# A graph layer on one core: TensorE picks a fourth tile in one of every eight halves

## The chip, the cores and the metric

The kernel runs on one NeuronCore of a Trainium2 chip. What counts is the device time of one execution in microseconds (us), as the median of several runs. The engines are named as in the profile: PE (TensorE, matrix products; PEld is its loading of weights), DVE (VectorE), ACT (ScalarE), POOL (GpSimd, which here issues gathers), SP (SyncE, which here issues plain transfers). Each runs its own instruction stream in order, and they meet at semaphores.

## The reference

A graph layer over 3125 nodes of 96 features and 103125 edges (sorted by destination, 17 attributes each). All inputs are float32.

```python
h = jnp.maximum(_layernorm(x), 0.0)                 # 3125 x 96
r = jax.nn.relu(edge_attr @ W1.T + b1)              # 103125 x 96
w = r @ W2.T + b2
msg = w * h[src]
agg = jax.ops.segment_sum(msg, dst, num_segments=3125)
out = x + jax.nn.relu(h @ Ws.T + bs + agg @ Wn.T + bn)
```

## The kernel before

**Tiling.** The edges are cut into 806 tiles of 128. Four tiles are a block (202 of them), four blocks a half (16 tiles), two halves a unit (32 tiles). There are 25 whole units, 0 to 24, and a rest of two blocks. Every engine works through blocks ("turns"), each on its own piece of the work. Tiles of a half lie in `g_sb[k]` (called `gathered` in the profile), k being 0 or 1 for the first or second half of a unit.

**Where h[src] comes from.** There are three sources. (1) GpSimd issues an indirect gather per tile (line 449), 128 rows of `h_rows` by the numbers in `idx`. (2) The last `PEG = 3` tiles of each half come from TensorE: VectorE compares the source numbers with each of `NC = 25` node groups and writes 0/1 matrices (`pick`, line 877), TensorE multiplies them with three bf16 parts of h (`h_part`, line 712, 25 products per tile) into a bank of PSUM, and VectorE sums the three parts into `gathered` (line 910, `evacuate`). (3) In the second half of each odd unit from 3 on, one more tile is fetched row by row: 80 small transfers on SP's queue and 48 on ACT's (line 285) into `row_sb`, and from there into its place (`deliver`). GpSimd so issues 13, 13, 13 and 12 gathers for the four halves of two units.

**A turn of TensorE** (line 717) is one layer-1 product (line 667, of the next block, from `stackT`), four layer-2 products (line 683) and four scatter products (line 695), and after each of these eight one slot of picking products (line 712), two or three of them, 18 or 19 per turn. Float32 products run as two passes. In the last-but-two turn of a unit come two products of the output (`final`). The accumulation of tile j goes to bank `peg_bank` of two, and its first product waits until VectorE has emptied that bank (`evac_done`).

**A turn of VectorE** (line 932): evacuate a finished tile, where there is one at the start of a half; then the message (line 902: layer-2 result times gathered rows, for four tiles), the one-hot matrix for the scatter (line 917), the picks of this quarter for the next half, the addition of a scatter result (line 930), and part of the attributes' preparation (lines 797, 803). At the first turn of a half it also makes `srcx` (line 864), the source numbers as float16, from `srcb`.

**SP** issues for each half a transposing transfer `stackT<-stack`, without which layer 1 of that half can't start, and behind it in the same queue the load of the next `idx`, which first waits until the gathers of the half that used that buffer have landed (lines 338 to 344).

**Loops.** TensorE runs units 0 and 1 straight, then a loop whose body is one unit (`pe.Fori(2, UNITS)`, line 741, 23 passes). VectorE, SP and ACT run loops whose body is two units (lines 1053, 409, 602), GpSimd as well (line 461). In the body of TensorE's loop stand 290 passes of products, each with a load of weights.

Of the kernel before, what the change touches and what calls it, by code (L numbers as in the profile page):

```python
# [19 lines left out]
PEG = (3, 3)  # L20
# [3 lines left out]
UPEG = sum(PEG)  # L24
PMAX = max(PEG)
# [20 lines left out]
assert AGGW >= N + WIN and KS <= P and 0 < REST <= HALF and TILES - UNITS * UNIT * BLOCK <= HTILES - PMAX  # L46
PICKS = PMAX * TILE
# [6 lines left out]
ROW_J = HTILES - PMAX - 1  # L54
ROW_TILES = [(2 * u + 1) * HTILES + ROW_J for u in range(3, UNITS, PAIR)]
ROW_GROUPS = len(ROW_TILES)
assert UNITS % PAIR == 1 and ROW_GROUPS == UNITS // PAIR - 1 and max(b for _, b in ROW_TURNS.values()) == TILE and HTILES - PMAX - ROW_J == 1


def peg_before(u, k):  # L60

    return UPEG * u + (0 if k else -PEG[0])


def peg_slices(k):

    work = [(j, c) for j in range(PEG[k]) for c in range(NC)]
# [14 lines left out]
def peg_ends(k, q):  # L82

    return [j for j, c in peg_slices(k)[q] if c == NC - 1]


def peg_bank(k, j):
    return (j + k * PEG[0]) % BANKS


def peg_reuse(k, j):

    order = [peg_bank(a, b) for a in range(2) for b in range(PEG[a])] * 2
    at = UPEG + j + k * PEG[0]
    return next(d for d in range(1, at) if order[at - d] == order[at])


def gnn_layer(nc, x, src, src_rows, row_src, dst, attr, attr_rows, w1, w1_part, b1, w2, ws, wn, out):
# [10 lines left out]
    with ExitStack() as ctx:  # L109
# [60 lines left out]
        srcb = [sb(f"srcb{k}", [NP, PICKS], i32) for k in range(2)]  # L170
        srcx = [sb(f"srcx{k}", [NP, PICKS], fp16) for k in range(2)]
        pick = [sb(f"pick{k}", [NP, NC, PMAX, PICK_ROW], bf16) for k in range(2)]
# [63 lines left out]
        def known(i):  # L236
            return isinstance(i, int)

# [5 lines left out]
        def landed(u, s):  # L244

            if known(u) and u < 0:
                return 0
            k, q = s // HALF, s % HALF
            each = max(0, min(BLOCK, HTILES - PEG[k] - q * BLOCK))
            first = BLOCK if k == 0 else each  # L250
            if known(u) and u == UNITS:
# [7 lines left out]
        def last_slot(eng, at):  # L259

            v, a = at
            if a == 0 and not (known(v) and v == 0):
                eng.wait_ge(row_copied, 16 * v)
            else:
                eng.wait_ge(gathered[UNIT - 1], 16 * v + 16 * (2 + a))
# [30 lines left out]
        assert max(c for k in range(2) for j, c in peg_slices(k)[0]) < NC * (HALF - 1) // HALF  # L296
# [17 lines left out]
        def _(sp):  # L314
# [11 lines left out]
            def load_half(u, k, at=None, parts=(None, None), first=None):  # L326

                h = 2 * u + k
                wait_count(sp, srcx_done, h - 1)
                if not (known(u) and h == 0):  # L330
                    last_tiles = src_rows[bass.ds(h * HTILES + HTILES - PMAX, PMAX), :]
                    sp.dma_start(srcb[k][:, :], last_tiles.rearrange("t e -> (t e)").unsqueeze(0)
                                 .broadcast_to([NP, PICKS])).then_inc(srcb_in[k], 16)
# [57 lines left out]
            def pair(v):  # L391
# [8 lines left out]
                load_half(u + 1, 0, (v, 0), (None, slots[0]), first=v if rows else None)  # L400
                transpose(u + 1, 0)
                load_half(u + 1, 1, (v, 0), slots[1:3])
                transpose(u + 1, 1)
                load_half(u + 2, 0, (v, 1), slots[3:5])
                transpose(u + 2, 0)
                load_half(u + 2, 1, (v, 1), slots[5:7])
# [30 lines left out]
        def _(pool):  # L437
# [19 lines left out]
            gather(0, 1, HTILES - PEG[1])  # L457
            with pool.Fori(1, 1 + PAIR) as u:
                gather(u, 0, HTILES - PEG[0])
                gather(u, 1, HTILES - PEG[1])  # L460
            with pool.Fori(1 + PAIR, UNITS, PAIR) as u:
                gather(u, 0, HTILES - PEG[0])
                gather(u, 1, HTILES - PEG[1] - 1)
                gather(u + 1, 0, HTILES - PEG[0])
                gather(u + 1, 1, HTILES - PEG[1])
# [160 lines left out]
        def _(pe):  # L626
# [73 lines left out]
            def gather(u, s, slot):  # L700
# [4 lines left out]
                if q == 1 and slot == 0:  # L705
                    pe.wait_ge(pick_done, picks_before(2 * u + k, HALF))
                for j, c in peg_slot(k, q, slot):
                    ps = ps_g[peg_bank(k, j)]
                    if c == 0:
                        wait_count(pe, evac_done, peg_before(u, k) + j - peg_reuse(k, j) + 1)  # L710
                    at = PMAX - PEG[k] + j
                    last = mm(ps[:, 0:NPARTS * D], pick[k][:, c, at, 0:TILE],  # L712
# [4 lines left out]
            def turn(u, s, last=False):  # L717
# [3 lines left out]
                for j in range(BLOCK):  # L721
                    if not (known(u) and UNIT * u + s < 1):
                        layer2(*((u, s - 1) if s >= 1 else (u - 1, s + UNIT - 1)), j)
                    if not (early or last):
                        gather(u, s, j)
                for j in range(BLOCK):
                    if not (known(u) and UNIT * u + s < 2):
                        scatter(*((u, s - 2) if s >= 2 else (u - 1, s + UNIT - 2)), j)
                    if not (early or last):
                        gather(u, s, BLOCK + j)  # L730

            for s in range(UNIT):
# [5 lines left out]
                turn(0, s)  # L738
# [43 lines left out]
        def _(dve):  # L782
# [85 lines left out]
            def picks(u, k, q, part):  # L868

                h = 2 * u + k  # L870
                if q == 0 and part == 0:
                    wait_count(dve, peg_done, peg_before(u - 1, k) + PEG[k])
                cols = slice((PMAX - PEG[k]) * TILE, PICKS)
                c0, c1 = NC * q // HALF, NC * (q + 1) // HALF
                mid = c1 - PICKS_LATE
                for c in range(mid, c1) if part else range(c0, mid):
                    last = v.tensor_scalar(pick[k][:, c, PMAX - PEG[k]:PMAX, 0:TILE],  # L877
# [5 lines left out]
            def message(u, s, pos=None):  # L883
# [6 lines left out]
                if q == HALF - 1:  # L890
                    wait_count(dve, evac_done, peg_before(u, k) + PEG[k])
# [14 lines left out]
            def evacuate(u, k, j):  # L906

                dve.wait_ge(peg_done, peg_before(u, k) + j + 1)
                wait_count(dve, msg_done, HALF * (2 * u + k))
                v.tensor_reduce(g_sb[k][:, HTILES - PEG[k] + j, :],  # L910
                                ps_g[peg_bank(k, j)][:, 0:NPARTS * D].rearrange("p (n f) -> p f n", n=NPARTS),
# [20 lines left out]
            def turn(u, s, last=False, pos=None):  # L932
                k, q = s // HALF, s % HALF
                if pos is not None and s == 0:
                    pos = (pos[0], 0) if pos[1] else (pos[0] - 1, 1) if not known(u) or u > 1 else None
# [4 lines left out]
                before = not (known(u) and UNIT * u + s == 0)  # L940
                more = not last and not (known(u) and u == UNITS)
                eu, ek, eq = (u, k, q - 1) if q else (u, 0, HALF - 1) if k else (u - 1, 1, HALF - 1)
                if q == 0:
                    for j in peg_ends(ek, eq) if not known(eu) or 0 < 2 * eu + ek else []:
                        evacuate(eu, ek, j)
                if before:
                    message(pu, ps, pos)
                if q == 0 and more:
                    src_offsets(nu, nk)
                if before:  # L950
                    one_hot(pu, ps)
                if more:
                    picks(nu, nk, q, 0)
                if adds:
                    at = window(qu, qs)
                if more:
                    picks(nu, nk, q, 1)
                if s == CHUNK_S + 1 and not (known(u) and u == 0):
                    dve.wait_ge(chunk_done, u)
                if adds:  # L960
                    aggregate(qu, qs, at)
                if s == CHUNK_S and not (known(u) and u == 0):
                    chunk(u - 1)
                if 0 < q < HALF - 1:
                    for j in peg_ends(k, q) if not (last or known(u) and 2 * u + k == 0) else []:
                        evacuate(u, k, j)
# [80 lines left out]
            def pair(n):  # L1047
                for a in range(PAIR):
                    for s in range(UNIT):
                        turn(unit_of((n, a)), s, pos=(n, a))  # L1050

            pair(0)
            with dve.Fori(1, UNITS // PAIR) as n:
                pair(n)
            for s in range(REST):
                turn(UNITS, s, last=True, pos=(UNITS // PAIR, 0))
# [94 lines left out]
```

## Time and profile before

| what | value |
|---|---|
| median of 3 runs | 834.4 us (834.21 to 835.39) |
| the profiled execution | 833.97 us |
| its span, first to last instruction | 832.1 us |
| mean granted clock of TensorE | 0.978 |
| busy: PE, PEld | 786.0 us (94%), 713.9 us (86%) |
| busy: DVE, POOL, ACT | 78%, 75%, 28% of the span |
| gathers by GpSimd (line 449) | 632 from `h_rows`, 957 ns each |
| picking products (line 712) | 3675, 25 for each of 147 tiles |
| evacuations (line 910) | 147 of 447 ns |

Busy shares are sums over the span. The profiled execution's own time is 1.9 us over its span, and 0.4 us under the median of the runs. A product's duration in the profile includes the overlap with the next; the time between the starts of two products tells what one costs.

### The profile page before, as it was taken

The page shows a single profiled execution, that of the slowest core. Times are in us where ns is not written, and L with a number is a line of the kernel's source. Part 1 is how long each engine was busy: PE and PEld are TensorE (multiplying, and loading weights), DVE is VectorE, ACT ScalarE, POOL GpSimd, SP SyncE. Part 2 cuts the span into 40 slices and gives each one's busy share as a digit, 9 for nine tenths or more (in the row PEclk, how much of TensorE's full clock was granted, in tenths as well). Part 3 has the DMA queues.
Part 4 walks back from the last instruction along what each step waited for, and adds up shares of the span by engine and source line. Part 5 has one row for each costly group of instructions (what it writes and reads, how often), then busy time and mean ns, then how long its engine had stood idle before and what let it go on. Part 6 is the DMA issues. An engine that isn't in the chain of part 4 may idle for free.

```text
span 832.1 us, 27581 instructions
## 1 busy us (share of the span) xinstructions
PE 786.0 (94%) x7240; PEld 713.9 (86%) x7240; DVE 650.2 (78%) x2310; ACT 234.2 (28%) x376; POOL 623.8 (75%) x657
## 2 busy tenths in 40 slices
PE   1699999999999999999999999999999899999996
PEld 1599999998998899899998888898898799999996
DVE  8978877877878678688787777787777687787884
ACT  8722222222222223123222222222222122222221
POOL 7777777777777777777777777777777777777774
PEclk9699999999999999999999999999999999999997
DMA  7764344435435433534534544444353354345451
GB/s 202 147 115 103 85 101 101 94 85 119 92 85 103 106 84 85 123 84 89 123 84 86 112 95 89 103 104 89 83 123 87 85 106 103 84 102 108 93 115 32
DMA packets 161243, 83.41 MB, mean 100 GB/s; under 512 B 136750, under 2 KB 149920, under 8 KB 161166
## 3 DMA queue, kind: packets, MB, share of 16 engines
q1 hardware_dynamic: 136228, 49.46, 28.4%
q0 software_dynamic: 20736, 31.89, 17.8%
q10 hardware_dynamic: 4202, 1.36, 0.7%
q14 instruction: 70, 0.57, 0.2%
q8 instruction: 7, 0.11, 0.1%
HBM read 52.97 MB, written 2.40 MB: 67 GB/s over the span
## 4 chain that ended last, share of the span: by engine, by line
PE 36%; POOL 24%; issue 15%; DMA 10%; SPq 10%; DVE 2%; ACT 1%; POOLq 0%; DVEq 0%
POOL gathered L449 24%; PE ps_g L712 21%; PE ps_l L683 8%; SPq L285 6%; DMA gathered<-h_rows,idx 5%; PE ps_ag L695 5%; DMA stackT<-stack 4%; PE ps_l L667 2%; SPq L278 2%; SPq L366 1%; DVE msg L902 1%; DMA x_sb<-x_in 1%; ACT h_sb L512 1%; DVE pick L877 0%; DMA idx<-src_half 0%
## 5 line engine op out<-in xcount | busy, mean ns | idle before, releaser
L449 POOL DMA_INDIRECT gathered<-h_rows,idx x632 | 604.6, 957 | 192.7 <-issue 188.2
L712 PE MATMUL ps_g<-h_part,pick 125*128 125x288 bf16 x3675 | 678.3, 287 | 0.0
L712 PEld LDWEIGHTS ps_g<-h_part,pick 125*128 125x128 bf16 x3675 | 361.1, 116 | 15.0
L877 DVE TENSOR_SCALAR pick<-srcx 125x384 bf16<-125x384 f16 x1250 | 344.2, 343 | 4.1 <-issue 3.2
L683 PE MATMUL ps_l<-w_sb,relu 97*128 97x96 f32 x1616 | 292.3, 264 | 0.0
L683 PEld LDWEIGHTS ps_l<-w_sb,relu 97*128 97x128 f32 x1616 | 266.3, 193 | 21.5
L695 PEld LDWEIGHTS ps_ag<-hot,msg 128*96 128x96 f32 x1616 | 232.5, 166 | 25.3 <-DVE msg L902 3.2
L695 PE MATMUL ps_ag<-hot,msg 128*96 128x32 f32 x1616 | 226.5, 223 | 2.9 <-DVE msg L902 2.5
L527 ACT ACTIVATE relu<-ps_l 96x512 f32<-96x512 f32 x202 | 119.3, 592 | 368.6 <-PE ps_l L667 208.6
L902 DVE TENSOR_TENSOR msg<-ps_l,gathered 128x384 f32<-128x384 f32 x202 | 112.2, 555 | 99.4 <-PE ps_l L683 90.9
L495 ACT CAST stack<-nat_r 128x816 bf16<-128x816 f32 x52 | 45.6, 877 | 210.9 <-DVE nat_r L797 203.2
L667 PE MATMUL ps_l<-stackT,w_s 122*96 122x512 bf16 x202 | 78.1, 388 | 21.9 <-DMA stackT<-stack 15.9
L910 DVE TENSOR_REDUCE gathered<-ps_g 128x96 f32<-128x288 f32 x147 | 65.8, 447 | 20.4 <-issue 20.4
L917 DVE TENSOR_TENSOR hot<-local,iota_f 128x128 f32<-128x128 f32 x202 | 57.6, 285 | 6.9 <-DVE srcx L864 1.9
L667 PEld LDWEIGHTS ps_l<-stackT,w_s 122*96 122x96 bf16 x202 | 24.8, 123 | 32.1 <-issue 21.0
L490 ACT CAST stack<-nat 128x816 bf16<-128x816 f32 x52 | 45.2, 869 | 0.3 <-DMA nat<-attr_half 0.3
L930 DVE TENSOR_TENSOR aggT<-aggT,ps_ag 96x32 f32 x202 | 35.1, 174 | 2.0 <-PE ps_ag L695 1.6
L984 DVE SCALAR_TENSOR_TENSOR fin_sb<-ps_l,x_sb 125x96 f32<-125x96 f32 x25 | 6.4, 258 | 37.0 <-PE ps_l L683 34.5
L864 DVE TENSOR_SCALAR srcx<-srcb,first 125x384 f16<-125x384 int32 x50 | 22.8, 456 | 0.0
L803 DVE TENSOR_TENSOR stack<-nat_r,stack 128x272 bf16<-128x272 f32 x52 | 22.5, 432 | 0.0
L797 DVE TENSOR_TENSOR nat_r<-nat,stack 128x272 f32<-128x272 f32 x52 | 22.3, 429 | 0.0
L449 POOL DMA_INDIRECT gathered<-x_in,idx x16 | 17.5, 1093 | 5.8 <-issue 4.3
(83 smaller groups left out, 119.2 us busy)
## 6 DMA issues: line engine op xcount, KB each, us to landing
row_sb<-h_rows SPq DMA_DIRECT2D x880, 0.4 KB
gathered<-h_rows,idx POOLq DMA_INDIRECT x632
srcb<-src_rows SPq DMA_DIRECT2D x51, 187.5 KB
row_sb<-h_rows ACTq DMA_DIRECT2D x528, 0.4 KB
nat<-attr_half SPq DMA_DIRECT2D x53, 136.0 KB
out_rows<-fin_sb ACTq DMA_DIRECT2D x24, 46.9 KB
x_sb<-x_in SPq DMA_DIRECT2D x1, 1050.0 KB
idx<-src_half SPq DMA_DIRECT2D x52, 8.0 KB
```

What stands on the lines that cost most here:

```text
L285: eng.dma_start(row_sb[p:p + 1, :], h_dram[bass.ds(r, 1), :]).then_inc(rows_in, 16)
L449: pool.indirect_dma_start(g_sb[k][:, j, :], None, rows[:, :], bass.IndirectOffsetOnAxis(ap=idx_sb[k][:, j:j + 1], axis=0)).then_inc(gather ...
L495: a.copy(stack[k][:, :, 3 * ED:6 * ED].rearrange("p t (n f) -> p t n f", n=3), nat_r[:, :, :].unsqueeze(2).broadcast_to([P, HTILES, 3, ED] ...
L527: a.activation(r_sb[s % RBUFS][0:D, :], ps_l1[s % 2][0:D, :], ACT.Relu).then_inc(relu_done, 1)
L667: mm(ps_l1[s % 2][0:D, :], w1_s[:, :], stackT[k][0:KS, q * BLOCK:(q + 1) * BLOCK, :].rearrange("k t e -> k (t e)"), start=True, stop=True) ...
L683: last = mm(ps_l2[s % 2][:, j * D:(j + 1) * D], r_sb[s % RBUFS][:, j * TILE:(j + 1) * TILE], w2_sb[:, :], start=True, stop=True)
L695: last = mm(ps_ag[s % 2][0:D, 0:WIN], msg[s % 2][:, j, :], hot[s % 2][:, j, :], start=(j == 0), stop=(j == BLOCK - 1))
L712: last = mm(ps[:, 0:NPARTS * D], pick[k][:, c, at, 0:TILE], h_part[:, c].rearrange("p n f -> p (n f)"), start=(c == 0), stop=(c == NC - 1))
L877: last = v.tensor_scalar(pick[k][:, c, PMAX - PEG[k]:PMAX, 0:TILE], srcx[k][:, cols].rearrange("p (j e) -> p j e", e=TILE), float(c), None ...
L902: v.tensor_tensor(msg[s % 2][:, :, :], ps_l2[s % 2][:, 0:BLOCK * D].rearrange("p (j f) -> p j f", j=BLOCK), g_sb[k][:, q * BLOCK:(q + 1) * ...
L910: v.tensor_reduce(g_sb[k][:, HTILES - PEG[k] + j, :], ps_g[peg_bank(k, j)][:, 0:NPARTS * D].rearrange("p (n f) -> p f n", n=NPARTS), AX.X, ...
L917: v.tensor_tensor(hot[s % 2][:, :, :], local[:, bass.ds(b * BLOCK, BLOCK)].unsqueeze(2).broadcast_to([P, BLOCK, WIN]), iota_f[:, 0:WIN].un ...
```

## The change

`PEG` becomes a single number, 3, and `PEGS = (3, 4)`. In the second half of every fourth unit (4, 8, ..., 24) TensorE makes four tiles, a whole block, and GpSimd issues 12 gathers instead of 13. Six gathers move so to TensorE and VectorE. In the turns of those halves TensorE makes 25 products, and VectorE evacuates one tile per turn, after its message. VectorE's picks for them have 512 columns instead of 384; `srcb[1]` and `srcx[1]` have 512 columns in every unit.

Four units now make 25 picked tiles, and two banks are used in turn, so once in four units two tiles in a row share a bank (`SEAM = (2, 0)`: the first tile of the first half of the third unit). There the first four slots of the turn hold no picking products, its 18 stand in the last four slots, and the first of them waits for the evacuation of the tile just before it.

The position of a unit is now (n, i), i being 0 to 3. The bodies of TensorE's and VectorE's loops are four units (`quad`): units 1 to 4 stand straight, and a loop of five passes follows. GpSimd's loop and SP's have bodies of four units too; ACT's is unchanged. TensorE's loop body has 4 x 290 + 25 = 1185 passes of products, each with its load of weights.

```diff
-PEG = (3, 3)
+PEG = 3
+PEGS = (3, 4)
 BANKS = 2
...
+QUAD = 4
+QUADS = UNITS // QUAD
+QUAD_PEG = 2 * QUAD * PEG + 1
+SEAM = (2, 0)
...
+def peg(at, k):
+
+    return PEGS[1] if at[1] == QUAD - 1 and k == 1 and not (known(at[0]) and at[0] < 0) else PEG
...
-def peg_slot(k, q, slot):
-
-    part = peg_slices(k)[q]
-    return part[slot * len(part) // SLOTS:(slot + 1) * len(part) // SLOTS]
+def peg_slot(at, k, q, slot):
+
+    part, idle = peg_slices(at, k)[q], SLOTS // 2 * ((at[1], k, q) == (*SEAM, 0))
+    n = SLOTS - idle
+    return part[(slot - idle) * len(part) // n:(slot - idle + 1) * len(part) // n] if slot >= idle else []
...
+def peg_bank(at, k, j):
+
+    n, i = at
+    index = PEG * (2 * i + k) + j + (known(n) and n < 0)
+    return (index + ((i, k) >= SEAM)) % BANKS
+
+
+def peg_reuse(at, k, j):
+
+    return 1 if (at[1], k, j) == (*SEAM, 0) else BANKS
...
-            pair(0)
-            with sp.Fori(1, ROW_GROUPS) as v:
-                pair(v)
-            pair(ROW_GROUPS)
+            pair(0, 0, 0)
+            with sp.Fori(0, QUADS - 1) as n:
+                pair(PAIR * n + 1, n, PAIR)
+                pair(PAIR * n + 2, n + 1, 0)
+            pair(ROW_GROUPS, QUADS - 1, PAIR)
...
-            for s in range(UNIT):
-                turn(1, s)
-            with pe.Fori(2, UNITS) as u:
-                for s in range(UNIT):
-                    turn(u, s)
+            def quad(n):
+                for i in range(QUAD):
+                    for s in range(UNIT):
+                        turn(unit_at((n, i)), s, at=(n, i))
+
+            quad(0)
+            with pe.Fori(1, QUADS) as n:
+                quad(n)
...
+                if q and four:
+                    for j in peg_ends(at, k, q - 1):
+                        evacuate(u, at, k, j)
```

TensorE, first turn of a unit, as it stands in the loop before (line 667 layer 1, 683 layer 2, 712 picking; ISA and REGISTER_ALU rows are waits and counts):

```order
L667 MATMUL ps_l<-stackT,w_s 96x512
L674 ISA
L242 REGISTER_ALU
L683 MATMUL ps_l<-w_sb,relu 128x96
L704 ISA
L242 ISA
L712 MATMUL ps_g<-h_part,pick 128x288 x2
L683 MATMUL ps_l<-w_sb,relu 128x96
L712 MATMUL ps_g<-h_part,pick 128x288 x2
L683 MATMUL ps_l<-w_sb,relu 128x96
L712 MATMUL ps_g<-h_part,pick 128x288 x2
L683 MATMUL ps_l<-w_sb,relu 128x96
```

In the changed kernel the same turn of the loop's third unit (its lines are 712 layer 1, 728 layer 2, 740 scatter, 758 picking):

```order
L712 MATMUL ps_l<-stackT,w_s 96x512
L719 REGISTER_ALU
L728 MATMUL ps_l<-w_sb,relu 128x96
L749 ISA
L728 MATMUL ps_l<-w_sb,relu 128x96 x3
L740 MATMUL ps_ag<-hot,msg 96x32
L275 REGISTER_ALU
L758 MATMUL ps_g<-h_part,pick 128x288 x4
L740 MATMUL ps_ag<-hot,msg 96x32
L758 MATMUL ps_g<-h_part,pick 128x288 x5
L740 MATMUL ps_ag<-hot,msg 96x32
L758 MATMUL ps_g<-h_part,pick 128x288 x4
```

The picking products have left the slots behind layer 2, and a wait (the row of line 275) stands ahead of the first of them, behind one scatter product.

GpSimd, the body of its loop before, two units:

```order
L449 DMA gathered<-h_rows,idx 128x96 x13
L242 REGISTER_ALU
L449 DMA gathered<-h_rows,idx 128x96 x12
L445 ISA
L242 ISA
L449 DMA gathered<-h_rows,idx 128x96 x13
L242 REGISTER_ALU
L449 DMA gathered<-h_rows,idx 128x96 x13
L461 REGISTER_ALU
L461 COMPARE_AND_BRANCH
```

In the changed kernel the third and fourth unit of its loop's body, with what follows (a gather is now line 491):

```order
L491 DMA gathered<-h_rows,idx 128x96 x13
L275 REGISTER_ALU
L491 DMA gathered<-h_rows,idx 128x96 x12
L487 ISA
L275 ISA
L491 DMA gathered<-h_rows,idx 128x96 x13
L275 REGISTER_ALU
L491 DMA gathered<-h_rows,idx 128x96 x12
L508 REGISTER_ALU
L508 COMPARE_AND_BRANCH
```

The last half of the four units has 12 gathers, where it had 13.

## Rows read from the trace of the kernel before

**Rows 1.** The page, part 1: busy time, share of the span, instructions.
```profile
PE 786.0 (94%) x7240; PEld 713.9 (86%) x7240; DVE 650.2 (78%) x2310; ACT 234.2 (28%) x376; POOL 623.8 (75%) x657
```

**Rows 2.** All waits, longest first: total us, times, longest one.
```profile
DVE msg L902 <- PE ps_l L683: 90.9, 119, 4.4
...
DVE gathered L910 <- issue: 20.4, 10, 2.4
...
PE ps_l L667 <- DMA stackT<-stack: 15.9, 13, 3.2
...
POOL gathered L449 <- DMA idx<-src_half: 3.3, 8, 1.2
...
POOL gathered L449 <- DVE msg L902: 2.4, 8, 0.3
```

**Rows 3.** Line 449 alone: ns min/median/max, first and last start in us.
```profile
L449 POOL DMA_INDIRECT gathered<-h_rows,idx x632: 940/944/2771, 25.9 to 822.0; - x158
```

**Rows 4.** Timeline of TensorE at four starts of a half or unit: start, us, instruction.
```profile
176.25 0.38 PE L667 MATMUL ps_l<-stackT,w_s 122*96 122x512 bf16 x1
...
690.88 0.38 PE L667 MATMUL ps_l<-stackT,w_s 122*96 122x512 bf16 x1
...
752.22 0.38 PE L667 MATMUL ps_l<-stackT,w_s 122*96 122x512 bf16 x1
...
813.86 0.38 PE L667 MATMUL ps_l<-stackT,w_s 122*96 122x512 bf16 x1
```

**Rows 5.** Timeline of TensorE from a unit's start; x2, x3 are passes in a row.
```profile
404.65 0.38 PE L667 MATMUL ps_l<-stackT,w_s 122*96 122x512 bf16 x1
404.87 0.36 PE L683 MATMUL ps_l<-w_sb,relu 97*128 97x96 f32 x2
...
406.40 0.53 PE L712 MATMUL ps_g<-h_part,pick 125*128 125x288 bf16 x3
406.77 0.28 PE L695 MATMUL ps_ag<-hot,msg 128*96 128x32 f32 x2
```

**Rows 6.** Busy us of each engine in stretches, last three: PEclk, DMA share, GB/s.
```profile
core 0: us, PE busy (x) PEld busy (x) DVE busy (x) ACT busy (x) POOL busy (x), PEclk, DMA share, GB/s
30.00:120.00 90.00, 88.14 (x773) 80.45 (x774) 76.45 (x263) 28.98 (x53) 68.97 (x70) 0.92 0.56 112
...
270.40:272.60 2.20, 0.29 (x3) 0.00 (x0) 1.89 (x8) 0.28 (x1) 1.69 (x2) 1.00 1.03 188
272.80:276.10 3.30, 3.30 (x20) 2.87 (x20) 0.39 (x1) 0.99 (x2) 2.69 (x3) 0.64 0.28 78
...
590.40:592.50 2.10, 0.15 (x2) 0.00 (x0) 1.94 (x7) 0.04 (x1) 1.76 (x2) 1.00 0.86 121
592.60:596.00 3.40, 3.40 (x32) 3.08 (x33) 1.27 (x5) 1.33 (x2) 2.62 (x3) 1.00 0.42 123
```

**Rows 7.** DMA queues: 30 to 120 us, then 120 to 820 us.
```profile
q8 instruction: 6, 0.10, 0.5%
...
q14 instruction: 59, 0.48, 0.2%
```

**Rows 8.** Timeline of VectorE at two starts of a unit (373 and 405 us).
```profile
377.10 0.46 DVE L910 TENSOR_REDUCE gathered<-ps_g 128x96 f32<-128x288 f32 x1 [1.84 <-issue]
...
403.59 1.90 DVE L877 TENSOR_SCALAR pick<-srcx 125x384 bf16<-125x384 f16 x7
...
405.85 0.45 DVE L910 TENSOR_REDUCE gathered<-ps_g 128x96 f32<-128x288 f32 x1
```

**Rows 9.** Timeline of the tail, all engines.
```profile
817.88 1.03 PE L683 MATMUL ps_l<-w_sb,relu 97*128 97x96 f32 x8
...
818.75 0.79 PE L695 MATMUL ps_ag<-hot,msg 128*96 128x32 f32 x8
...
821.04 1.11 PE L683 MATMUL ps_l<-w_sb,relu 97*128 97x96 f32 x8
...
824.89 0.56 DVE L902 TENSOR_TENSOR msg<-ps_l,gathered 128x384 f32<-128x384 f32 x1 [1.84 <-DMA gathered<-h_rows,idx]
```

More of the change, by code:

```diff
@@ L23 @@
 SLOTS = 2 * BLOCK
-UPEG = sum(PEG)
-PMAX = max(PEG)
 WIN = 32
@@ L53 @@
 ROW_TURNS = {4 + i: (80 + 4 * i, 84 + 4 * i) for i in range(PAIR * UNIT - 4)}
-ROW_J = HTILES - PMAX - 1
+ROW_J = HTILES - PEG - 1
 ROW_TILES = [(2 * u + 1) * HTILES + ROW_J for u in range(3, UNITS, PAIR)]
 ROW_GROUPS = len(ROW_TILES)
[L57 to L67, printed above, removed]
+assert UNITS % PAIR == 1 and ROW_GROUPS == UNITS // PAIR - 1 and max(b for _, b in ROW_TURNS.values()) == TILE and PEGS == (PEG, BLOCK) and ROW_J % BLOCK == 0
@@ new lines, with known, place, before @@
+QUAD = 4
+QUADS = UNITS // QUAD
+QUAD_PEG = 2 * QUAD * PEG + 1
+SEAM = (2, 0)
+assert UNITS % QUAD == 1 and QUAD == 2 * PAIR and QUADS == ROW_GROUPS // 2 + 1
+def known(i):
+    return isinstance(i, int)
+def place(u):
+    return (u - 1) // QUAD, (u - 1) % QUAD
+def before(at):
+    return (at[0], at[1] - 1) if at[1] else (at[0] - 1, QUAD - 1)
+def behind(at):
+    return (at[0], at[1] + 1) if at[1] < QUAD - 1 else (at[0] + 1, 0)
+def peg(at, k):
+    return PEGS[1] if at[1] == QUAD - 1 and k == 1 and not (known(at[0]) and at[0] < 0) else PEG
@@ L77, in picks_before, with peg_ends @@
 def picks_before(h, q):
     return HALF * (h - 1) + 1 + q
[L82 to L95, printed above, removed]
+def peg_ends(at, k, q):
+    return [j for j, c in peg_slices(at, k)[q] if c == NC - 1]
+def peg_bank(at, k, j):
+    n, i = at
+    index = PEG * (2 * i + k) + j + (known(n) and n < 0)
+    return (index + ((i, k) >= SEAM)) % BANKS
@@ L169, in gnn_layer @@
         idx_sb = [sb(f"idx{k}", [P, HTILES], i32) for k in range(2)]
-        srcb = [sb(f"srcb{k}", [NP, PICKS], i32) for k in range(2)]
-        srcx = [sb(f"srcx{k}", [NP, PICKS], fp16) for k in range(2)]
-        pick = [sb(f"pick{k}", [NP, NC, PMAX, PICK_ROW], bf16) for k in range(2)]
+        srcb = [sb(f"srcb{k}", [NP, PEGS[k] * TILE], i32) for k in range(2)]
+        srcx = [sb(f"srcx{k}", [NP, PEGS[k] * TILE], fp16) for k in range(2)]
+        pick = [sb(f"pick{k}", [NP, NC, PEGS[k], PICK_ROW], bf16) for k in range(2)]
         nat = [sb(f"nat{k}", [P, HTILES, ED]) for k in range(2)]
@@ L259, in last_slot, with unit_at @@
         def last_slot(eng, at):
[L261 to L265, printed above, removed]
+            n, i = at
+            if i == 0 and known(n) and n == 0:
+                eng.wait_ge(gathered[UNIT - 1], landed(1, UNIT - 1))
+            elif i == 1:
+                eng.wait_ge(gathered[UNIT - 1], landed(1, UNIT - 1) + 16 * n + 16)
+            elif i % PAIR == 0:
+                eng.wait_ge(row_copied, 32 * n + 8 * i)
+        def unit_at(at):
+            return QUAD * at[0] + 1 + at[1]
         def rows_free(eng, v):
@@ L456, in _, with pair @@
             pool.wait_ge(h_out, 32 * len(CHUNKS))
[L457 to L465, printed above, removed]
+            gather(0, 1, HTILES - PEG)
+            def pair(u, rows, last):
+                gather(u, 0, HTILES - PEG)
+                gather(u, 1, HTILES - PEG - rows)
+                gather(u + 1, 0, HTILES - PEG)
+                gather(u + 1, 1, HTILES - last)
+            pair(1, 0, PEGS[0])
+            pair(1 + PAIR, 1, PEGS[1])
+            with pool.Fori(1 + QUAD, UNITS, QUAD) as u:
+                pair(u, 1, PEGS[0])
+                pair(u + PAIR, 1, PEGS[1])
             gather(UNITS, 0, TILES - UNITS * UNIT * BLOCK)
@@ L715, in gather, with turn @@
                         last.then_inc(peg_done, 1)
-            def turn(u, s, last=False):
+            def turn(u, s, last=False, at=None):
                 early = known(u) and u == 0 and s < HALF
@@ L724, in turn @@
                     if not (early or last):
-                        gather(u, s, j)
+                        gather(u, s, j, at)
                 for j in range(BLOCK):
@@ L866, in src_offsets, with picks @@
                 dve.wait_ge(srcx_done, h + 1)
-            def picks(u, k, q, part):
-                h = 2 * u + k
+            def picks(u, k, q, part, at):
+                count = peg(at, k)
                 if q == 0 and part == 0:
-                    wait_count(dve, peg_done, peg_before(u - 1, k) + PEG[k])
-                cols = slice((PMAX - PEG[k]) * TILE, PICKS)
+                    wait_count(dve, peg_done, peg_after(before(at), k))
+                rows = slice(PEGS[k] - count, PEGS[k])
+                cols = slice(rows.start * TILE, rows.stop * TILE)
                 c0, c1 = NC * q // HALF, NC * (q + 1) // HALF
@@ L876, in picks @@
                 for c in range(mid, c1) if part else range(c0, mid):
-                    last = v.tensor_scalar(pick[k][:, c, PMAX - PEG[k]:PMAX, 0:TILE],
+                    last = v.tensor_scalar(pick[k][:, c, rows, 0:TILE],
                                            srcx[k][:, cols].rearrange("p (j e) -> p j e", e=TILE), float(c), None,
@@ L933, in turn @@
                 k, q = s // HALF, s % HALF
+                at = pos or place(0)
                 if pos is not None and s == 0:
-                    pos = (pos[0], 0) if pos[1] else (pos[0] - 1, 1) if not known(u) or u > 1 else None
+                    pos = before(pos) if not known(u) or u > 1 else None
                 nu, nk = (u, 1) if s < HALF else (u + 1, 0)
@@ L960, in turn @@
                 if adds:
-                    aggregate(qu, qs, at)
+                    aggregate(qu, qs, win)
                 if s == CHUNK_S and not (known(u) and u == 0):
                     chunk(u - 1)
-                if 0 < q < HALF - 1:
-                    for j in peg_ends(k, q) if not (last or known(u) and 2 * u + k == 0) else []:
-                        evacuate(u, k, j)
+                if 0 < q < HALF - 1 and not four:
+                    for j in peg_ends(at, k, q) if not (last or known(u) and 2 * u + k == 0) else []:
+                        evacuate(u, at, k, j)
                 if q == 2 and more:
@@ L1045, in _, with quad @@
                 turn(0, s)
-            def pair(n):
-                for a in range(PAIR):
+            def quad(n):
+                for i in range(QUAD):
                     for s in range(UNIT):
[L1050 to L1054, printed above, removed]
+                        turn(unit_at((n, i)), s, pos=(n, i))
+            quad(0)
+            with dve.Fori(1, QUADS) as n:
+                quad(n)
             for s in range(REST):
-                turn(UNITS, s, last=True, pos=(UNITS // PAIR, 0))
+                turn(UNITS, s, last=True, pos=(QUADS, 0))
             message(UNITS, REST - 1)
```

82 lines of the change are left out of this document (46 added, 36 removed).

## The prediction, made before the change was run

> **What bounds the kernel now.** I read four things, in this order: the busy times, who waits for whom, the pace of GpSimd's gathers, and the times at which TensorE starts its units. PE is busy 94% of the span, GpSimd 75% [rows 1]; by that TensorE seems the bound. The pace of the gathers corrects this: 632 of them run from 25.9 to 822.0 us, that is 796.1 / 631 = 1.26 us each, and the engine waits for others only 3.3 + 2.4 us in all [rows 2, 3]. What is not "busy" is the fixed pause behind each gather. So GpSimd works without a break from 26 us to the end, and the end follows its last gather.
>
> TensorE is close behind. Its units start at 690.88 and 752.22, two units apart and with nothing in between to wait for: 30.67 us per unit [rows 4]. GpSimd needs 25.5 gathers x 1.26 = 32.1 us. From 176.25 (unit 5) to 813.86 (the rest, "unit 25") are 20 units, 20 x 30.67 = 613.4 us, but 637.6 passed [rows 4]: TensorE lost 24.2 us. Its waits name the reason, the transposed attributes `stackT`, 15.9 us in 13 times, the rest being slower clock behind such waits [rows 2, 6]. `stackT` is late because SP's queue holds it behind a load that waits for gathers to land. So these 24.2 us are TensorE running ahead of GpSimd and being held. VectorE follows TensorE: 90.9 us of waiting for layer 2 [rows 2].
>
> **The change part by part.**
> *Six gathers leave GpSimd*: 6 x 1.26 = 7.6 us. If that were all, the span would be 832.1 - 7.6 = 824.5.
>
> *Six tiles come to TensorE*. Three picking passes take 406.77 - 406.40 = 0.37 us, so 0.123 each, 25 make 3.1 us, six tiles 18.5 us [rows 5]. TensorE's four units become 4 x 30.67 + 3.1 = 125.8 us, GpSimd's 101 x 1.26 = 127.3 us. The slack of 24.2 us that TensorE had is spent on this: 24.2 - 18.5 = 5.7 us are left from unit 5 on. From here each further microsecond on TensorE counts, and the sum has to be made on TensorE's path: 832.1 - 24.2 + 18.5 = 826.4. At the end of the kernel there is a little more: layer 2 of the last block is done at 821.04 + 1.11 = 822.15, and its message starts at 824.89, when its gather has landed [rows 9]. Those 2.7 us go if GpSimd is early: 826.4 - 2.7 = 823.7.
>
> *The seam*, six times. At the start of a unit (TensorE's layer 1 at 404.65) VectorE ends the evacuation of the last tile at 405.85 + 0.45 = 406.30, 1.65 us later, since seven picks, an addition and the attributes stand ahead of it [rows 5, 8]. Now TensorE wants that bank. Ahead of the first picking product it still has layer 1 (0.22), eight passes of layer 2 (818.75 - 817.88 = 0.87 where nothing is between them) and one scatter product (two passes, at most 2 x 0.79 / 8 = 0.2) [rows 5, 9], 1.3 us. The wait is 1.65 - 1.3, with the signal 0.4 us, six times 2.4 us. Bounds: 0 and 0.6 each. Before, this evacuation was waited for by no one so soon.
>
> *TensorE's loop of four units.* Before, 30 to 120 us, TensorE fetched its code: 6 packets, 0.10 MB, while it ran 773 passes with 774 loads of weights [rows 6, 7], so some 16 KB per 258 instructions, 64 bytes each. From 120 to 820 us that queue (q8) has not one packet, the only queue of instructions in the list is q14: the loop's body, 580 instructions and some waits, 37 KB, stays with the engine [rows 7]. The new body has 1185 passes with as many loads, 152 KB. VectorE's loop shows the other case: the queue q14 goes on fetching, 59 packets from 120 to 820 us, and at each turn of its loop VectorE stands still ("issue"), 20.4 us in 10 times, 2.04 each, 1.84 in the one at 377 us [rows 2, 7, 8]. No row shows how much TensorE can keep beyond 37 KB. The bounds are 0 (all is kept) and some 2.8 us per turn of the loop (VectorE's pause and more, as TensorE's packets are twice as large); I take VectorE's 2.04 us, as four times the size that is shown to stay is a long way. The loop of five passes turns back four times: 4 x 2.04 = 8.2 us. All of it counts: TensorE has nothing to hide it behind, and the waits of the others are not over by it.
>
> The Trainium skill, page "Runtime: NRT & Kernel Launch", section "Instruction fetch mechanics", says that TensorE's instruction memory has 128 KiB (2048 instructions, the others' 32 KiB), and that a taken branch to a target outside its present two pages makes a fetch that execution waits for. By the size, the new body would be fetched anew on each pass, as in my sum. By the rule of two pages alone, the old body of over two pages should have paused at each turn too; q8 is empty there, so the trace does not agree with that part [rows 7].
>
> *The clock.* A pause of TensorE can cost more than itself. After the idle stretch that ended at 272.7 the clock was granted at 0.64 over 3.3 us, which is half speed (1.2 GHz) for most of it and a loss of some 1.7 us; after one of about the same length that ended at 592.6 it stayed at 1.00 [rows 6]. The new pauses are about as long. Between one and two of the four, 2.5 us; bounds 0 and 6.8.
>
> *VectorE*. Seven picks take 1.90 us, 0.26 each [rows 8]; with 512 columns in place of 384 at most a third more, 0.09, 25 per half, 2.2 us, and one evacuation more, 0.45. This happens in two different halves of four units. In each turn VectorE waits for layer 2, 0.76 us as a mean over 119 times [rows 2], 3 us per half, which covers the 2.2. In the half with four tiles TensorE's turns are 0.8 us longer, which covers the evacuation. Zero, then; if that cover is gone, up to 0.7 us per turn. VectorE's own loop turns back less often, which was hidden and saves nothing. The wider `srcb` and the halved number of turns in SP's loop change no transfer on a path.
>
> Sum on TensorE's path: 823.7 + 2.4 + 8.2 + 2.5 = 836.8 us of span, 4.7 more than now. GpSimd's path would end at 824.5 and is hidden: it is then GpSimd that waits, for buffers whose messages come late. The profiled execution is 0.4 us under the median, so on the scale of the runs the forecast is 834.4 + 4.7 = 839.1.
>
> **The rivals.** *The code stays* (on the faster side). If TensorE keeps 152 KB, the four pauses and the clock fall away: 823.7 + 2.4 = 826.1 of span, just over GpSimd's 824.5; the time is 828.4, 0.7% less. For it: no row shows TensorE's limit. Against it: VectorE, whose body is of two units, already fetches anew. A chance of 0.12.
>
> *The pauses are short or partly covered* (no change). TensorE's sequencer may be further ahead of its array than VectorE's is, and no pause long enough for the clock: 4 x 1.2 and no clock give 823.7 + 2.4 + 4.8 = 830.9; with 2.0 each and no clock 834.1. So 833 to 836 on the scale of the runs. A chance of 0.17: 0.13 within 0.2%, 0.03 under it, 0.01 over it.
>
> *VectorE becomes late* (slower still). If a pick of 512 columns takes more than a third longer, or the seam and the 512 columns upset the order in which VectorE and TensorE meet, each of the four turns of the half ahead of a four-tile half can cost 0.5 us: 6 x 4 x 0.5 = 12 us at most, 845 to 848. It decides from the point where the extra time per turn is over the 0.76 us that VectorE waits. 0.08.
>
> **How the numbers follow.** The forecast, refetched code with pauses of about 2 us on a path without slack, has 0.63, the others as above. Its own ends: pauses of 1.4, no clock, no seam: 823.7 + 5.6 = 829.3 of span, 831.6 as time; pauses of 2.8, seam 0.6, clock four times: 823.7 + 3.6 + 11.2 + 6.8 = 845.3, 847.6 as time. The range 831 to 846 leaves out the first rival and part of the last. About 0.2% (1.7 us) is what a measurement of this kernel can tell from no change: faster by more than that has 0.12 + 0.03 + 0.02 (the forecast's low end) = 0.17, within it 0.13, slower 0.61 + 0.08 + 0.01 = 0.70.
>
> **What would show it.** Right: q8 fetches through the whole span; four pauses of TensorE marked "issue" at the starts of units 9, 13, 17 and 21, VectorE's at the same places; waits of picking products for evacuations, some 0.4 us, six times; waits for `stackT` nearly gone; GpSimd waiting for messages from the middle on. Wrong: no packets of q8 after the second pass, or gathers that still run at 1.26 us to the end, with the end 7.6 us earlier; or, on the other side, VectorE without any wait for layer 2 in the halves ahead of the four-tile ones.

## The result and the profile after

The changed kernel takes 841.75 us (median of four runs, 841.21 to 842.44), the one before 834.89 beside it (834.21 to 835.85): 0.83% slower, ratio 1.0083 with an interval of 1.0070 to 1.0096. The forecast was 839.1 (831 to 846). The profiled execution has a span of 840.3 us where it had 832.1, so 8.2 us are to be explained.

The page of the changed kernel, part 1, and the instruction queues of part 3 (packets, MB, share of 16 engines), answering to [rows 1] and [rows 7]:

```profile
PE 804.0 (96%) x7390; PEld 729.8 (87%) x7390; DVE 648.1 (77%) x2316; ACT 234.5 (28%) x376; POOL 620.6 (74%) x651
...
q8 instruction: 70, 1.15, 0.6%
q14 instruction: 89, 0.73, 0.3%
```

TensorE has its 150 passes more. Its queue of code, silent from 120 to 820 us before the change, now moves 62 of its 70 packets in that stretch:

```profile
q8 instruction: 62, 1.02, 0.6%
```

TensorE's waits and GpSimd's (total us, times, longest), answering to [rows 2]:

```profile
POOL gathered L491 <- issue: 182.5, 598, 0.5
DVE msg L952 <- PE ps_l L728: 107.8, 147, 2.1
...
POOL gathered L491 <- DVE msg L952: 16.3, 29, 2.5
...
PE ps_l L712 <- issue: 7.0, 4, 1.9
POOL gathered L491 <- DMA idx<-src_half: 5.4, 15, 1.2
...
PE ps_l L712 <- DMA stackT<-stack: 2.4, 2, 1.2
...
PE ps_g L758 <- DVE gathered L960: 2.0, 6, 0.3
```

Read from below, with the last line first: six waits of picking products for an evacuation, which are the seams; waits for `stackT` down from 15.9 us to 2.4; four waits of TensorE for nothing but its own code; and GpSimd, which never waited more than 0.3 us for a message before, now waits up to 2.5. The bound has moved from GpSimd to TensorE. Part 4 of the page says the same by engine: GpSimd's 24% of the chain that ended last have become 2%.

Where the time went can be read from six starts of a half (timeline of TensorE in the changed kernel: start, us, instruction):

```profile
102.52 0.38 PE L712 MATMUL ps_l<-stackT,w_s 122*96 122x512 bf16 x1
...
118.08 0.38 PE L712 MATMUL ps_l<-stackT,w_s 122*96 122x512 bf16 x1
...
133.78 0.38 PE L712 MATMUL ps_l<-stackT,w_s 122*96 122x512 bf16 x1
...
149.34 0.38 PE L712 MATMUL ps_l<-stackT,w_s 122*96 122x512 bf16 x1
...
164.46 0.38 PE L712 MATMUL ps_l<-stackT,w_s 122*96 122x512 bf16 x1
...
183.07 0.38 PE L712 MATMUL ps_l<-stackT,w_s 122*96 122x512 bf16 x1
```

A first half takes 15.12 us (149.34 to 164.46), a second one 15.56 (102.52 to 118.08). The half with the seam took 15.70 instead of 15.12, 0.58 more. The half with four tiles took 18.61 instead of 15.56, 3.05 more. These repeat in each group of four units.

At the end of every pass of the loop stands a pause. The first and what the clock did after each of the four (columns as in [rows 6]):

```profile
310.37 0.66 PE L758 MATMUL ps_g<-h_part,pick 125*128 125x288 bf16 x4
312.79 0.41 PE L712 MATMUL ps_l<-stackT,w_s 122*96 122x512 bf16 x1 [1.76 <-issue]
```

```profile
312.80:316.10 3.30, 3.30 (x17) 2.86 (x18) 0.46 (x1) 0.59 (x1) 2.48 (x3) 0.59 0.47 90
441.00:442.80 1.80, 0.18 (x2) 0.00 (x0) 1.17 (x5) 0.00 (x0) 1.19 (x3) 1.00 0.27 62
443.00:446.30 3.30, 3.30 (x32) 2.98 (x33) 1.55 (x4) 0.59 (x1) 1.50 (x2) 1.00 0.43 89
...
571.70:575.00 3.30, 3.30 (x19) 2.79 (x19) 0.85 (x2) 0.59 (x1) 1.42 (x2) 0.67 0.43 91
...
701.70:705.00 3.30, 3.30 (x18) 2.79 (x19) 0.72 (x2) 0.59 (x1) 1.98 (x3) 0.63 0.39 80
```

After three of the four the clock was granted at 0.59 to 0.67, mostly the lower level, 1.2 GHz: 17 to 19 passes in 3.3 us instead of 32. After the one that ended at 442.9 it stayed at 2.4 GHz.

The account of TensorE's path up to the start of the rest (layer 1 at 817.67 before, at 829.76 now, 12.1 us later) and behind it:

| term | forecast | measured | from |
|---|---|---|---|
| waits for GpSimd and their clock, gone | -24.2 | -24.2 | rows 4, the kernel before in both columns |
| six tiles | +18.5 | +18.3 | 6 x 3.05 |
| six seams | +2.4 | +3.5 | 6 x 0.58 |
| four pauses | +8.2 | +7.7 | 1.94, 1.91, 2.03, 1.84 over the usual time of such halves |
| clock behind them | +2.5 | +5.4 | 1.75, 0.08, 1.80, 1.75 over the usual time of the half after |
| waits for `stackT` that stay | 0 | +1.8 | 1.4 at 257.7, 0.4 in two more |
| start of the kernel | 0 | -0.5 | layer 1 of unit 1 at 52.55, 53.07 before |
| from there to the end | -2.7 | -3.9 | 840.3 - 829.76 = 10.5, 832.1 - 817.67 = 14.4 |
| sum | +4.7 | +8.1 | 840.3 - 832.1 = 8.2 |

The tail is shorter since no gather is awaited there (timeline of the changed kernel, answering to [rows 9]): the message of the last block starts 0.57 us after VectorE's previous work, when layer 2 is ready, where it had waited 1.84 us for a gather.

```profile
829.76 0.38 PE L712 MATMUL ps_l<-stackT,w_s 122*96 122x512 bf16 x1
...
834.19 0.56 DVE L952 TENSOR_TENSOR msg<-ps_l,gathered 128x384 f32<-128x384 f32 x1 [0.57 <-PE ps_l L728]
```

### The profile page after: what moved, and what is told of

Read it like the earlier page. It is cut to its first block, busy times and chain, and to the rows that moved or that the text cites. A ratio compares the mean times of both kernels' runs of the same rounds, so it can differ in the third digit from the quotient of the medians.

```text
span 840.3 us, 27639 instructions
## 1 busy us (share of the span) xinstructions
PE 804.0 (96%) x7390; PEld 729.8 (87%) x7390; DVE 648.1 (77%) x2316; ACT 234.5 (28%) x376; POOL 620.6 (74%) x651
## 4 chain that ended last, share of the span: by engine, by line
PE 77%; SPq 11%; issue 6%; POOL 2%; DMA 2%; DVE 1%; ACT 0%; DVEq 0%; POOLq 0%
PE ps_g L758 46%; PE ps_l L728 16%; PE ps_ag L740 10%; SPq L325 6%; PE ps_l L712 4%; POOL gathered L491 2%; SPq L407 2%; SPq L318 2%; DMA stackT<-stack 1%; SPq L373 1%; PE ps_l L698 1%; PE ps_l L704 1%; DMA gathered<-h_rows,idx 0%; DVE pick L927 0%; SPq L365 0%
## 5 line engine op out<-in xcount | busy, mean ns | idle before, releaser
L758 PE MATMUL ps_g<-h_part,pick 125*128 125x288 bf16 x3825 | 692.4, 287 | 2.0 <-DVE gathered L960 2.0
L758 PEld LDWEIGHTS ps_g<-h_part,pick 125*128 125x128 bf16 x3825 | 374.2, 115 | 22.9 <-DVE gathered L960 2.7
L927 DVE TENSOR_SCALAR pick<-srcx 125x384 bf16<-125x384 f16 (+1 forms) x1250 | 338.8, 338 | 10.6 <-issue 10.3
L952 DVE TENSOR_TENSOR msg<-ps_l,gathered 128x384 f32<-128x384 f32 x202 | 112.3, 556 | 113.7 <-PE ps_l L728 107.8
L960 DVE TENSOR_REDUCE gathered<-ps_g 128x96 f32<-128x288 f32 x153 | 68.3, 446 | 8.7 <-issue 8.7
L913 DVE TENSOR_SCALAR srcx<-srcb,first 125x512 f16<-125x512 int32 (+1 forms) x50 | 22.4, 448 | 0.0
```

Of the source, the lines that this page charges most:

```text
L758: last = mm(ps[:, 0:NPARTS * D], pick[k][:, c, PEGS[k] - peg(at, k) + j, 0:TILE], h_part[:, c].rearrange("p n f -> p (n f)"), start=(c == ...
L927: last = v.tensor_scalar(pick[k][:, c, rows, 0:TILE], srcx[k][:, cols].rearrange("p (j e) -> p j e", e=TILE), float(c), None, ALU.is_equal)
L952: v.tensor_tensor(msg[s % 2][:, :, :], ps_l2[s % 2][:, 0:BLOCK * D].rearrange("p (j f) -> p j f", j=BLOCK), g_sb[k][:, q * BLOCK:(q + 1) * ...
L960: v.tensor_reduce(g_sb[k][:, HTILES - peg(at, k) + j, :], ps_g[peg_bank(at, k, j)][:, 0:NPARTS * D].rearrange("p (n f) -> p f n", n=NPARTS ...
```

## The experiments

The theory: the bound is TensorE's path; its loop of four units is fetched anew on each pass, which costs a pause and mostly a drop of the clock at each turn back; the same loop on the kernel before would be hidden. The rivals: the pauses belong to the fourth tile or to VectorE's loop; the cost goes with the amount of code; GpSimd or SP sets the end. Each edit is against the kernel named; "before" is the median of the kernel before on the same chip.

**1. The changed kernel, TensorE's loop written out.**

```diff
-            with pe.Fori(1, QUADS) as n:
+            for n in range(1, QUADS):
                 quad(n)
```

> The changed kernel, TensorE's five passes of its loop written out one behind the other, so that no branch goes back; nothing else differs. Theory (each turn back of TensorE's loop costs a pause for code, and three of four a clock drop): the four pauses (7.7 us) and the clock behind them (5.3 us) go; q8 goes on fetching as now; the span falls from 840.3 to about 827.3, the time to 828 to 831, below the kernel before. Rival (the pauses come from the fourth tile or from VectorE's own loop, which turns back at the same place): the pauses stay, 840 to 842.

Measured: 834.86 us (before 833.28), ratio 1.0013 (1.0002 to 1.0025). The four pauses are gone. Those of VectorE's loop are still there:

```profile
DVE gathered L960 <- issue: 8.7, 4, 2.5
```

So the first theory holds against its rival. But the gain is 0.70 percentage points of the 0.83, and not the 1.6% that 13 us would be. The profile (span 834.5; this execution is one of the longer ones of this kernel, 836.4 us) shows what came in between; its waits:

```profile
PEld ps_l L712 <- DMA stackT<-stack: 8.2, 4, 3.6
PE ps_l L712 <- DMA stackT<-stack: 7.9, 5, 3.3
```

Both rows tell of the same waits, once for the products and once for the weights. The longest, in the timeline of SP's queue and of TensorE:

```profile
248.06 1.46 SPq L325 DMA_DIRECT2D row_sb<-h_rows  x4
252.59 3.84 SPq L407 DMA_TRANSPOSE stackT<-stack  x1
```

```profile
259.24 0.42 PE L712 MATMUL ps_l<-stackT,w_s 122*96 122x512 bf16 x1 [3.28 <-DMA stackT<-stack]
```

Between SP's last row transfer (ended 249.5) and the transpose lies the turn back of SP's own loop, whose body is now four units too. SP's branch starts at 249.66 and its next instruction at 252.20; in the kernel before (branch at 248.79, next at 249.08) it took 0.3 us. The issue of the transpose itself took 3.84 us here and 1.86 there, for which no run gives a reason, so the turn back is some 2.2 us of this delay and not the whole of it. Three of the five waits, 6.5 of the 7.9 us, stand in the first half behind a turn back of SP's loop.

**2. The changed kernel, eight units in TensorE's loop body** (one turn back, not four; edit: group 1 written out, the loop from 2 in steps of 2 with two groups in it).

> The changed kernel with two groups of four units in TensorE's loop body (two passes), so that the loop turns back once and not four times. Theory of a pause per turn back: one pause is left, and the gain is three quarters of that of the straight version, 840.3 - 0.75 x 13 = 830.5 of span, some 832.5 as time. Rival (the cost goes with the amount of code fetched, not with the turns back): no gain, since as much is fetched.

Measured: 835.68 us (before 833.28), ratio 1.0038 (1.0012 to 1.0065). One pause is left:

```profile
PE ps_l L712 <- issue: 2.0, 1, 2.0
```

q8 still has 62 packets. Nearly as much code is fetched as in the version with four turns back (70 packets), yet it is 0.45 percentage points faster: the cost goes with the turns back, not with the amount. The gain fell short as in 1, with 4.7 us of waits for `stackT`. Of these, 1.8 us stand in the first half behind a turn back of SP's loop (1.48 and 0.34, as in 1); where the others come from was not followed up.

**3. The kernel before, four units in TensorE's loop body, no fourth tile.**

```diff
-            for s in range(UNIT):
-                turn(1, s)
-            with pe.Fori(2, UNITS) as u:
+            for u in range(1, 5):
                 for s in range(UNIT):
                     turn(u, s)
+            with pe.Fori(5, UNITS, 4) as v:
+                for i in range(4):
+                    for s in range(UNIT):
+                        turn(v + i, s)
```

(units 1 to 4 stand straight ahead of it)

> The kernel before with TensorE's loop of four units instead of one, nothing else: the loop alone, without the fourth tile. Theory: five passes, four pauses of 1.9 to 2.1 us at its turns back, q8 with some 70 packets; but TensorE loses 24 us in waits for GpSimd in any case, so the pauses take their place and the time stays within 0.3% of before (834 to 837). Rival (the pause hits GpSimd or others directly): 8 to 13 us longer.

Measured: 832.92 us (before 833.28), ratio 0.9995 (0.9986 to 1.0004): no difference. The pauses are there (timeline of TensorE, the first of four):

```profile
310.12 0.49 PE L667 MATMUL ps_l<-stackT,w_s 122*96 122x512 bf16 x1 [2.18 <-issue]
```

and the waits for `stackT` have shrunk from 15.9 to 10.3 us. The loop by itself is free as long as TensorE has slack. It costs only together with the six tiles, which take that slack.

**4. and 5. How much code stays with TensorE: the kernel before with a body of three units, and of two** (the same edit with 3 and 2 for 4; units 1 to 3, or 1 and 2, straight).

> The kernel before with TensorE's loop of three units (some 1860 instructions, 119 KB, against 2500, 160 KB with four). Asks how much code stays with TensorE. If 128 KiB do: q8 falls silent after the second pass or so, no pauses, or at most pauses where the prefetch overwrites its start. If the limit is near 37 KB: q8 fetches on and six pauses of about 2 us appear. Time 833 to 836 in both, as TensorE's slack hides them.

> The kernel before with TensorE's loop of two units (some 1240 instructions, 79 KB). The body of one unit (40 KB) stays with the engine, the one of three (119 KB) was fetched anew at every pass. If the limit lies above 80 KB: q8 has some 8 to 10 packets and no pauses at the turns back. If below: 65 to 71 packets and ten pauses of about 2 us. The time is 833 to 836 in both, since TensorE's slack hides them.

Measured, one execution each: 834.08 us with three units and 837.4 with two (before 833.28 and 835.64). One execution tells of the time no more than that nothing large changed; the argument here rests on the queues and the pauses. The instruction queues of the two, three units first:

```profile
q8 instruction: 71, 1.16, 0.6%
q14 instruction: 70, 0.57, 0.2%
```

```profile
q14 instruction: 70, 0.57, 0.2%
q8 instruction: 12, 0.20, 0.1%
```

With three units (119 KB by the prediction's 64 bytes per instruction) TensorE stands still behind each of the six turns back, 1.8 to 2.2 us, as here (timeline of TensorE):

```profile
341.85 0.41 PE L667 MATMUL ps_l<-stackT,w_s 122*96 122x512 bf16 x1 [1.99 <-issue]
```

With two (79 KB) its queue has no packet between 180 and 820 us, and no product of TensorE waits with "issue" behind a turn back. The limit lies between. So the step that no row of the kernel before could settle, 37 KB kept and 152 KB unknown, is settled from both sides.

**6. The changed kernel, TensorE's and SP's loops written out.**

```diff
-            with sp.Fori(0, QUADS - 1) as n:
+            for n in range(QUADS - 1):
                 pair(PAIR * n + 1, n, PAIR)
                 pair(PAIR * n + 2, n + 1, 0)
```

(and TensorE's loop as in 1, and the wait of `rows_free` on `h_out` only for v = 0)

> The changed kernel with TensorE's and SP's loop passes written out. Theory (what took the place of TensorE's pauses in a1 is SP: its loop body of four units is fetched anew too, SP stands still for 2.7 us at each of four turns back, and the first transpose behind, of halves 15, 23, 31 and 39, is late, 8 us of waits for stackT): these waits go, the span falls from 834.5 to 827 to 829, the time to 829 to 831, under the kernel before. Rival (the waits for stackT come from SP waiting for gathers to land, since TensorE has caught up with GpSimd): the waits stay at other halves, 833 to 835.

Measured: 830.82 us (before 834.34), ratio 0.9962 (0.9948 to 0.9975), span 827.7. It is faster than the kernel before. The waits for `stackT` are down to 2.7 us:

```profile
POOL gathered L491 <- DVE msg L952: 4.0, 13, 0.3
...
PE ps_l L712 <- DMA stackT<-stack: 2.7, 3, 1.1
...
PE ps_g L758 <- DVE gathered L960: 2.0, 6, 0.3
```

The rival, that TensorE would be held by gathers that land late, falls: no half is held for more than 1.1 us. In the whole loop the clock stays at 2.4 GHz.

**7. The changed kernel, only SP's loop written out.**

> The changed kernel with only SP's loop passes written out; TensorE keeps its loop of four units. Theory: SP's four pauses cost the changed kernel only the 1.5 us at half 15 and some tenths at 23 and 31, since TensorE is late by its own pauses: 0 to 2 us less than 841.75, the four pauses of TensorE stay. Rival (SP's loop is the main cost): 5 us or more less.

Measured: 840.48 us (before 834.34), ratio 1.0074 (1.0055 to 1.0094). TensorE's four pauses are all there, and with them nearly the whole loss:

```profile
PE ps_l L712 <- issue: 7.4, 4, 2.0
```

SP's pauses alone cost the changed kernel about 0.1%, within the intervals' width. They cost several microseconds only when TensorE's own are gone. Written out one at a time, TensorE's loop gives 0.70 percentage points and SP's 0.09, together 0.79; written out both, they give 1.21 (1.0083 against 0.9962). Whichever is taken away alone, the other takes a part of its place.

**8. Version 6 with five idle slots at the seam.**

```diff
-    part, idle = peg_slices(at, k)[q], SLOTS // 2 * ((at[1], k, q) == (*SEAM, 0))
+    part, idle = peg_slices(at, k)[q], (SLOTS // 2 + 1) * ((at[1], k, q) == (*SEAM, 0))
```

> As a4_pe_sp_straight, and at the seam TensorE's picking products start one slot later (five idle slots of eight, not four). Theory of the seam's price (a wait of 0.33 to 0.46 us for the evacuation, six times): two scatter products and their gap fill the wait, which falls to 0.1 to 0.3 us; 0.5 to 1.5 us less than a4. Rival (the seam costs by its unmixed order of products, not by the wait): no difference.

Measured: 829.28 us (before 834.34), ratio 0.9939 (0.9924 to 0.9954). The waits at the seams are halved, from 2.0 us to:

```profile
PE ps_g L758 <- DVE gathered L960: 1.0, 6, 0.2
```

The gain is less than these 1.0 us. A half with a seam, from layer 1 to layer 1, was 15.70 us and is 15.58 (timeline of TensorE):

```profile
244.38 0.38 PE L712 MATMUL ps_l<-stackT,w_s 122*96 122x512 bf16 x1
...
259.96 0.38 PE L712 MATMUL ps_l<-stackT,w_s 122*96 122x512 bf16 x1
```

So 6 x 0.12 = 0.7 us of the 1.5 between the medians of 6 and 8 is seen on TensorE's path. The picking products start no earlier (1.71 us behind layer 1, 1.70 in the changed kernel); a scatter product now fills a part of the wait. The half is still 0.46 longer than one without a seam, while the wait in the rows is down to 0.17. The intervals of the two ratios just overlap, so more is not claimed. This is the best version, 0.6% faster than the kernel before.

**9. Version 8 with VectorE's loop written out as well** (its `Fori` made a `for`, as above).

> As a7_idle5, and VectorE's loop passes written out too. Its pause of 2 us at a turn back was hidden behind TensorE's; now TensorE has none there. If it is hidden by VectorE's slack all the same: no difference to a7 (within 0.1%). If it makes messages late for GpSimd: 1 to 2 us less, some 828.

Measured: 832.44 us (before 834.34), ratio 0.9981 (0.9970 to 0.9993). Neither expectation: it is slower than version 8. TensorE waits 6.5 us for `stackT` in 6 times, where version 8 has 2.3 us. The longest, in the timelines of SP's queue and of TensorE:

```profile
643.43 6.50 SPq L325 DMA_DIRECT2D row_sb<-h_rows  x16
650.09 3.48 SPq L407 DMA_TRANSPOSE stackT<-stack  x1
```

```profile
656.47 0.42 PE L712 MATMUL ps_l<-stackT,w_s 122*96 122x512 bf16 x1 [2.85 <-DMA stackT<-stack]
```

The transpose stood behind sixteen row transfers, but so does that of the same half in version 8, where it was issued 3.9 us earlier (timeline of SP's queue in version 8):

```profile
646.16 1.96 SPq L407 DMA_TRANSPOSE stackT<-stack  x1
```

TensorE itself was only 0.5 us later than there. So SP's queue was late in this half. Why VectorE's pauses, which no one waits for, should keep that from happening in version 8 was not settled; the profiled execution of this version is also one of its longer ones (834.21 us).

**10. The kernel before, TensorE's and SP's loops written out** (the edits of 1 and 6 on the kernel before).

> The kernel before, 13 gathers and three tiles per half as it was, with TensorE's and SP's loop passes written out: what a4_pe_sp_straight has, without the fourth tile and the seam. Theory (GpSimd's 632 gathers of 1.26 us set the end, and TensorE's time is slack there): no change, 833 to 835, so that the 3.5 us that a4 gains are the fourth tile's. Rival (straight code is faster by itself): 830 to 832, as a4.

Measured: 836.13 us (before 835.64), ratio 1.0003 (0.9994 to 1.0012): no difference. The gain of version 6 is not that of straight code. With the loops out of the way, the fourth tile is worth 0.4% (0.9962 against 1.0003), and with the shorter wait at the seam 0.6%.

## Why the prediction was right, and where it was off

*The bound now: GpSimd, TensorE held behind it by 24.2 us.* Right. Experiments 3 and 10 show the slack from both sides: four pauses put on TensorE change nothing, and taking loops away changes nothing.

*Six tiles, 18.5 us, on TensorE's path, where they use up the slack.* Right in size (18.3) and in place: GpSimd's waits for messages rose from 2.4 to 16.3 us. One sentence on the way does not follow: "5.7 us are left from unit 5 on" leaves out that GpSimd's end comes 7.6 us earlier too, and 24.2 - 18.5 - 7.6 is below zero. Nothing was left, which is why the sum was rightly made on TensorE's path; in experiment 6, without pauses, TensorE waits for `stackT` only 2.7 us in all.

*The seam, 0.4 us each.* Its mechanism was right, the wait is there six times. Mis-sized: 0.58. The wait in the rows is 0.33 of it (2.0 us in 6 times); that the rest comes from the slots, which no longer mix short and long products, is argued and not shown. Experiment 8 speaks for some such part: with half the wait, the half was only 0.12 us shorter.

*The loop of four units is fetched anew; 2.04 us at each of four turns back.* Right, 1.93 as a mean. That VectorE's pause was so good a stand-in is in part luck: SP's, measured in the same kernel, is 2.7. It is the term that decides the sign: without it and SP's loop the change is a gain (experiments 6 and 8).

The Trainium skill, page "Runtime: NRT & Kernel Launch", section "Instruction fetch mechanics", gives TensorE 128 KiB of instruction memory, and has execution wait for a fetch where a branch goes to a page outside the present two. The trace agrees with the first only roughly: a body of some 79 KB stays and one of some 119 KB is fetched anew, so a loop could not use the whole 128 KiB here. It does not agree with the second for TensorE: a body of 79 KB is more than two of q8's packets of 16 KB, and TensorE does not pause at its turns back.

*The clock, 2.5 us.* The term that was mis-sized most. Three of four pauses were followed by the lower clock, 5.4 us. The pauses before the change had shown both outcomes for one length [rows 6], and between one and two was a guess at the middle.

*"The wider `srcb` and the halved number of turns in SP's loop change no transfer on a path."* This step failed. SP's loop was counted as if only its number of turns mattered, while the body grew past what SP keeps: 2.7 us at each turn back instead of 0.3. It cost the changed kernel about 0.1% (1.0083 against 1.0074 in experiment 7, within the intervals; the one wait behind it is most of the 1.4 us at 257.7), and it hid 0.5 percentage points of gain in experiment 1 (1.0013 against 0.9962 in experiment 6).

*VectorE, zero.* Right, with more room than the forecast counted on: the picks of 512 columns took no longer than those of 384 (below). The cover is there as well: in the half ahead of the first four-tile half (149 to 164 us) VectorE still waits 2.8 us for layer 2.

*The tail, -2.7 us.* Mis-sized by 1.2 on the other side.

The rivals: the code does not stay, experiments 1, 4 and 5; VectorE is not late, it waits 107.8 us for layer 2, more than before. Its upper end was added up wrong: 12 us on top of the forecast would be 851, not 848. The forecast of 839.1 lies 2.7 us under the result. In spans the miss is 3.5: the clock 2.9, `stackT` 1.8 and the seams 1.1 on one side, the tail and the start -1.7 and the pauses and tiles -0.7 on the other, so errors in part cancelled. The other 0.8 is the scale: the profiled execution was 0.4 us under the median before the change and 0.4 over it after.

## What to carry to other kernels

A loop body is a size. Before a pattern is lengthened from one unit to four, count the instructions of each engine's body and look whether its instruction queue is silent while the loop runs: a body that no longer stays pays at each turn back, some 2 us here, and on TensorE the clock may fall behind it. Such a cost is invisible while the engine has slack, so an edit that spends the slack has to be summed together with the edit that adds the pause. And two hidden delays in two engines take each other's place: take away both before judging what either is worth.

## What the runs showed that was not expected

VectorE's picks got faster per column in the form for four tiles (groups of the changed kernel by form: busy us, mean ns of one):

```profile
L927 DVE TENSOR_SCALAR pick<-srcx 125x384 bf16<-125x384 f16 x1100 | 303.1, 343 | 9.8 <-issue 9.5
...
L927 DVE TENSOR_SCALAR pick<-srcx 125x512 bf16<-125x512 f16 x150 | 35.7, 304 | 0.8 <-issue 0.8
```

512 columns take 304 ns, 384 take 343. No run here tells why.

One more unit in a loop body on TensorE, from two to three, turned 12 packets of code into 71.

Taking pauses away from VectorE, which no engine waited for, made the kernel 0.4% slower (ratios 0.9981 against 0.9939, experiment 9 against 8).
